# A rotated copy of the fields: pairs laid out as (field, repetition) and fetched in pieces of 32 and 8 fields

## The chip, the cores and the metric

The kernel runs on one core of a Trainium2 chip. The metric is the device time of one execution in microseconds (us), lower is better. Three runs of the kernel before stand beside a fourth, profiled execution, from which all durations below come.

## The reference

The input is a batch of 1024 samples with 39 categorical fields. Each field selects a row of 16 numbers of its table, which gives x0 with shape (1024, 39, 16). Three layers of a compressed interaction network follow:

```
z  = relu(einsum('bhd,bkd,hks->bsd', x0, xk, W) + b)     # xk = x0 in the first layer, s = 128
xk = z[:, :64]     # to the next layer (first two layers)
direct.append(z[:, 64:])     # the last layer gives all 128
```

The direct parts are summed over the 16 dimensions (256 values a sample), 16 dense values are appended, and a small network with 512, 256 and 1 outputs gives the result. All of it is in float32.

In this text layer 0 is the code's name for the first layer (the change's title counts it as layer 1), and layers 1 and 2 are the two behind it.

## The kernel before, in words

**Tiles.** A tile is 32 samples by 16 dimensions, 512 columns (2 KB a row). There are 32 tiles. The fields are padded to 40. The sum over pairs (h, k) is a matrix product with pairs on the partitions: VectorE multiplies left and right factors (`product`, L630), TensorE multiplies the products by weights (`whole`, L389) and adds them up in a PSUM bank per layer.

**Layer 0.** Both factors are x0, so a pair (h, k) and a pair (k, h) share a product, and `w0a + w0b` is their summed weight. Pairs are counted by the field h and the distance delta = (k - h) mod 40, which runs over 21 values. With 3 repetitions on the partitions and 7 chunks behind each other, partition r*40 + h, chunk c holds delta = 3c + r. The right factor `x0_rot` [120 partitions, 7 chunks, 512] at that place is x0's row h + 3c + r, and the left factor `x0_left` [120, 512] is row h. The chunks form two groups, 0 to 3 and 4 to 6, each with one product instruction and 4 or 3 matmuls.

**How the rows get there.** GpSimd gathers the table rows of a tile (ten indirect DMAs, L335), SyncE writes them into a DRAM buffer of 60 rows (40, and the first 20 again, `save_x0`, L257), waits, and reads them back in `rotate_x0`: `x0_left` (L266) with 3 repetitions as the leading count, and for each group three transfers into `x0_rot` (L272), one a repetition, with 40 fields as the leading count and rows of 2 KB. Before each group of a later tile it waits until VectorE has made the tile before's product of that group.

**Layers 1 and 2** have a left factor from `x0_spread` (five slices a tile, L279), and a right one from the output of the layer before: ScalarE writes it (`leave`, L823), saves it to DRAM on its own queue (L829), and SyncE reads it back, 64 rows of DRAM on 128 partitions in rows of 8 KB (L286 for layer 1, L298 for layer 2). Their products are partly split into a high and a low part (ScalarE L790 and L798, GpSimd L346, VectorE L647).

**Order.** Every engine has its order written out by hand, step by step. In step s layer 0 works on tile s, layer 1 on tile s-1 and layer 2 on tile s-2. SyncE's step is `rotate_x0(s+1)`, slices 0 and 1 of tile s, the spread of layer 1 (waits for its save), `save_x0(s+2)`, slices 2 to 4, the spread of layer 2. ScalarE copies the left factor from `x0_left` or a slice into PSUM (`take_slice`, L778 and L780) before VectorE's product. Semaphores tie the engines; the first product of layer 0 waits for `rot_landed[0]`, its slice for `left_landed`.

Of the kernel before, what the change touches and what calls it, by code (L numbers as in the profile page):

```python
# [21 lines left out]
COLS = BT * DIM  # L22
# [4 lines left out]
PADDED = 40  # L27
FETCHES = PADDED // QUAD
FETCH_SLOTS = 4


DELTAS = PADDED // 2 + 1
REP0 = 3
ROWS0 = REP0 * PADDED
CH0 = DELTAS // REP0
SAVED_ROWS = PADDED + PADDED // 2


R, C = 8, 16
# [96 lines left out]
def build(nc, table, ids, bases, w0a, w0b, w1, w2, w1s, w2s, biases, dense_t, wt1, wt1d, wt2, wt3, out):  # L136
    ctx = ExitStack()
    with ctx:
        def sb(name, shape, dt=F32):
            return ctx.enter_context(nc.sbuf_tensor(name, shape, dt))  # L140
# [4 lines left out]
        def sem(name):  # L145
            return ctx.enter_context(nc.semaphore(name))
# [16 lines left out]
        x0_left = sb("x0_left", [ROWS0, COLS])  # L163
        x0_rot = sb("x0_rot", [ROWS0, CH0, COLS])
# [43 lines left out]
        left_landed = sem("left_landed")  # L208
        rot_landed = [sem(f"rot{g}_landed") for g in range(GROUPS[0])]
# [31 lines left out]

        x0_dram = nc.dram_tensor("x0_dram", (TILES, SAVED_ROWS, COLS), F32, kind="Internal")
        x1_dram = nc.dram_tensor("x1_dram", (TILES, HALF, COLS), F32, kind="Internal")
# [5 lines left out]
        def _(sp):  # L249
            def save_x0(t):  # L250
# [3 lines left out]
                for first, n in ((0, FETCHES), (PADDED, FETCHES // 2)):  # L254
                    dst = bass.AP(x0_dram, (t * SAVED_ROWS + first) * COLS,
                                  [[DIM, P], [QUAD * COLS, n], [1, DIM]])
                    sp.dma_start(dst, gathered[:, slot, 0:n, :]).then_inc(x0_saved[t % 2], 16)  # L257

            def rotate_x0(t):
                sp.wait_ge(x0_saved[t % 2], 32 * (t // 2 + 1))  # L260
                for g in range(GROUPS[0]):
                    if t > 0:
                        sp.wait_ge(made[0, g], t)
                    if g == 0:
                        src = bass.AP(x0_dram, t * SAVED_ROWS * COLS, [[0, REP0], [COLS, PADDED], [1, COLS]])
                        sp.dma_start(x0_left[:], src).then_inc(left_landed, 16)  # L266
                    c0, n = chunks_of(0, g)[0], len(chunks_of(0, g))
                    for r in range(REP0):
                        rows = slice(r * PADDED, (r + 1) * PADDED)
                        src = bass.AP(x0_dram, (t * SAVED_ROWS + REP0 * c0 + r) * COLS,  # L270
                                      [[COLS, PADDED], [REP0 * COLS, n], [1, COLS]])
                        sp.dma_start(x0_rot[rows, c0:c0 + n, :], src).then_inc(rot_landed[g], 16)  # L272

            def spread_x0(t, slices):
                for i in slices:
                    if t >= 2:
                        sp.wait_ge(slice_made, SLICE_NUMBER[t, 2, i] + 1)
                    src = bass.AP(x0_dram, (t * SAVED_ROWS + i) * COLS, [[0, C], [NI * COLS, R], [1, COLS]])
                    sp.dma_start(x0_spread[:, t % 2, i, :], src).then_inc(slice_landed[t % 2][i], 16)  # L279
# [328 lines left out]
        def _(dve):  # L608
            def factors(s, layer, g, chunks):

                if layer == 0:
                    dve.wait_ge(rot_landed[g], 16 * REP0 * (s + 1))
                    rows, right = ROWS0, x0_rot[:, chunks[0]:chunks[-1] + 1, :]
                else:
                    dve.wait_ge((x1_landed, x2_landed)[layer - 1], 16 * (s - layer + 1))
                    j = chunks[0] % NJ
                    spread = x1_spread if layer == 1 or s == TILES + 1 else x2_spread
                    rows, right = P, spread[:, j:j + len(chunks), :]
                at = (s, layer, g if layer else 0)
                dve.wait_ge(slice_made, SLICE_NUMBER[at] + 1)  # L620
                bank = SLICE_BANK[at]
                return x0_slice[0:rows, bank:bank + 1, :].to_broadcast([rows, len(chunks), COLS]), right
# [89 lines left out]
            s = TILES  # L712
# [25 lines left out]
            s = TILES + 1  # L738
# [24 lines left out]
        def _(act):  # L763
            def take_slice(s, layer, g):
                if there(s, layer):
                    at, t = (s, layer, g), s - layer
                    bank, held = SLICE_BANK[at], SLICE_HELD[at]
                    if layer == 0:
                        act.wait_ge(left_landed, 16 * (t + 1))
                    else:  # L770
                        act.wait_ge(slice_landed[t % 2][g], 16 * (t // 2 + 1))
                    if held is not None:
                        if held[1:] in BY_VECTOR:
                            act.wait_ge(half_made[held[1:]], count_half(held, HALVES - 1))
                        else:
                            act.wait_ge(made[0, 1] if held[1] == 0 else made[held[1:]], count(held))
                    if layer == 0:
                        nc.scalar.copy(x0_slice[0:ROWS0, bank, :], x0_left[:]).then_inc(slice_made, 1)  # L778
                    else:
                        nc.scalar.copy(x0_slice[:, bank, :], x0_spread[:, t % 2, g, :]).then_inc(slice_made, 1)  # L780
# [120 lines left out]
            s = TILES  # L901
# [27 lines left out]
            s = TILES + 1  # L929
# [97 lines left out]
```

## Time and profile before

| | |
|---|---|
| median of 3 runs | 1250.85 us (1249.34 to 1254.85) |
| the profiled execution's own time | 1252.14 us |
| its span | 1250.3 us |
| TensorE busy | 1186.5 us, 95%, 4208 matmuls |
| VectorE / ScalarE / GpSimd busy | 1108.5 / 793.3 / 1042.8 us |
| SyncE's DMA queue | 177.15 MB, 60.0% of 16 engines' span |
| ScalarE's DMA queue | 12.14 MB, 3.7% |
| gathers | 2.64 MB, 2.0% |

The span runs from the first to the last instruction. Busy time of an engine is the time in which an instruction ran on it; TensorE's matmul ends are modelled. The share of a DMA queue is the time its packets took, of 16 DMA engines over the span. The granted clock is TensorE's, 1.00 for full speed.

### The profile page before, as it was taken

To read this page: it belongs to the slowest core of one execution; us is meant where nothing else is said; L and a number is where in the kernel's file an instruction comes from. 1 tells how busy PE (TensorE), PEld (TensorE's weight loads), DVE (VectorE), ACT (ScalarE), POOL (GpSimd) and SP (SyncE) were. 2 spreads that over 40 slices of the span, in tenths; PEclk is the share of its full clock that TensorE was granted. 3 is DMA by queue.
4 is the path that set the end of the run, shared out by engine and by line. 5 is a ranking of instruction groups with operands and counts; after the bars stand their busy time and mean duration, and the time that the engine had idled before them with its cause. 6 is when DMAs were issued, how large, how long until landed. Compare 5 with 4: busy or idle time off the path is not lost.

```text
span 1250.3 us, 12987 instructions
## 1 busy us (share of the span) xinstructions
PE 1186.5 (95%) x4208; PEld 791.9 (63%) x4208; DVE 1108.5 (89%) x744; ACT 793.3 (63%) x892; POOL 1042.8 (83%) x483
## 2 busy tenths in 40 slices
PE   0479999999999999999999999999999999999998
PEld 0146666666666666666666666666666666676765
DVE  1279999999999899899999998899999988999885
ACT  1147677666776675666676666667667666757653
POOL 6658999999999988888999988888999988756662
PEclk9789999999999999999999999999999999999999
DMA  7778767777767667667667765757776666665420
GB/s 206 152 173 188 167 169 167 170 163 167 165 158 178 161 148 155 143 153 174 165 160 178 169 144 143 173 145 166 169 167 161 163 158 158 152 148 136 112 44 1
DMA packets 144762, 192.75 MB, mean 154 GB/s; under 512 B 74738, under 2 KB 80182, under 8 KB 136246
## 3 DMA queue, kind: packets, MB, share of 16 engines
q1 hardware_dynamic: 128078, 177.15, 60.0%
q10 hardware_dynamic: 6376, 12.14, 3.7%
q0 software_dynamic: 10240, 2.64, 2.0%
q8 instruction: 33, 0.54, 0.2%
q14 instruction: 35, 0.29, 0.1%
HBM read 179.55 MB, written 12.32 MB: 153 GB/s over the span
## 4 chain that ended last, share of the span: by engine, by line
PE 92%; DMA 4%; DVE 1%; POOL 1%; issue 1%; ACT 1%; SPq 0%; DVEq 0%; ACTq 0%; POOLq 0%
PE z L389 32%; PE z L401 12%; PE z L403 12%; PE z L416 12%; PE z L425 7%; PE z L427 7%; PE z L436 7%; DMA x_spread<-x_dram 1%; DMA x_dram<-x 1%; DVE prod L630 1%; PE z L452 1%; DMA x_rot<-x_dram 1%; PE z L463 1%; POOL gathered L335 1%; PE z L454 1%
## 5 line engine op out<-in xcount | busy, mean ns | idle before, releaser
L346 POOL TENSOR_TENSOR lo<-prod,hi 128x2048 fp32r<-128x2048 f32 x159 | 735.8, 4628 | 108.3 <-ACT hi L790 68.1
L630 DVE TENSOR_TENSOR prod<-x_slice,x_spread 128x2048 f32<-128x2048 f32 x224 | 510.9, 2282 | 68.8 <-ACT x_slice L780 58.5
L389 PE MATMUL z<-prod,w_sb 128*128 128x512 f32 (+1 forms) x960 | 439.4, 599 | 49.4 <-DVE prod L630 49.4
L790 ACT CAST hi<-prod 128x2048 fp32r<-128x2048 f32 x160 | 305.0, 1906 | 123.0 <-DVE prod L630 122.1
L335 POOL DMA_INDIRECT gathered<-table,idx x320 | 306.8, 959 | 80.5 <-issue 66.7
L389 PEld LDWEIGHTS z<-prod,w_sb 128*128 128x128 f32 (+1 forms) x960 | 184.3, 192 | 234.9 <-issue 223.6
L401 PE MATMUL z<-hi,w_lo 128*128 128x512 f32 x640 | 257.0, 402 | 10.3 <-ACT hi L790 10.3
L403 PE MATMUL z<-hi,w_hi 128*128 128x512 f32 x640 | 254.9, 398 | 0.0
L647 DVE TENSOR_TENSOR half_lo<-half_prod,half_hi 128x1024 fp32r<-128x1024 f32 x192 | 233.1, 1214 | 13.5 <-ACT half_hi L798 11.4
L798 ACT CAST half_hi<-half_prod 128x1024 fp32r<-128x1024 f32 x192 | 194.6, 1013 | 77.8 <-DVE half_prod L639 71.7
L639 DVE TENSOR_TENSOR half_prod<-x_slice,x_spread 128x1024 f32<-128x1024 f32 x192 | 235.1, 1224 | 1.3
L780 ACT COPY x_slice<-x_spread 128x512 f32<-128x512 f32 x320 | 188.0, 588 | 26.1 <-DVE prod L630 12.6
L416 PE MATMUL z<-lo,w_hi 128*128 128x512 f32 x640 | 187.6, 414 | 0.2 <-POOL lo L346 0.2
L425 PE MATMUL z<-half_hi,w_lo 128*128 128x512 f32 x384 | 177.3, 462 | 0.0
L630 DVE TENSOR_TENSOR prod<-x_slice,x_rot 120x2048 f32<-120x2048 f32 x64 | 128.9, 2014 | 30.0 <-DMA x_rot<-x_dram 30.0
L427 PE MATMUL z<-half_hi,w_hi 128*128 128x512 f32 x384 | 151.6, 395 | 0.0
L401 PEld LDWEIGHTS z<-hi,w_lo 128*128 128x128 f32 x640 | 121.4, 190 | 45.3 <-issue 10.1
L416 PEld LDWEIGHTS z<-lo,w_hi 128*128 128x128 f32 x640 | 120.3, 188 | 41.6 <-issue 14.8
L403 PEld LDWEIGHTS z<-hi,w_hi 128*128 128x128 f32 x640 | 121.4, 190 | 28.9
L436 PE MATMUL z<-half_lo,w_hi 128*128 128x512 f32 x384 | 132.9, 427 | 0.0
L427 PEld LDWEIGHTS z<-half_hi,w_hi 128*128 128x128 f32 x384 | 72.3, 188 | 29.6 <-issue 15.1
L425 PEld LDWEIGHTS z<-half_hi,w_lo 128*128 128x128 f32 x384 | 72.2, 188 | 29.5 <-issue 15.1
(41 smaller groups left out, 346.1 us busy)
## 6 DMA issues: line engine op xcount, KB each, us to landing
x_spread<-x_dram SPq DMA_DIRECT2D x64, 1024.0 KB, 7.2
x_spread<-x_dram SPq DMA_DIRECT2D x160, 256.0 KB, 5.6
x_rot<-x_dram SPq DMA_DIRECT2D x96, 320.0 KB
x_rot<-x_dram SPq DMA_DIRECT2D x96, 240.0 KB
x_dram<-x ACTq DMA_DIRECT2D x64, 128.0 KB, 6.2
x_left<-x_dram SPq DMA_DIRECT2D x32, 240.0 KB
gathered<-table,idx POOLq DMA_INDIRECT x320
x_dram<-gathered SPq DMA_DIRECT2D x32, 80.0 KB
```

The source lines that it names most:

```text
L335: pool.indirect_dma_start(gathered[:, slot, k, :], None, table, bass.IndirectOffsetOnAxis(idx[:, t * FETCHES + k:t * FETCHES + k + 1], 0)) ...
L346: nc.gpsimd.tensor_tensor(lo[:, slot], prod[:, PROD_SLOT[at]], hi[:, slot], ALU.subtract).then_inc(lo_made[layer, g], 1)
L389: mm = nc.tensor.matmul(z[layer][:], w, prod[0:rows, slot, k, :], start=(start and k == 0), stop=(stop and c == chunks[-1]))
L401: nc.tensor.matmul(z[layer][:], w_lo[layer][:, n, :], hi[:, slot, k, :], start=(start and k == 0), stop=False)
L403: mm = nc.tensor.matmul(z[layer][:], w_hi[layer][:, n, :], hi[:, slot, k, :], start=False, stop=False)
L416: mm = nc.tensor.matmul(z[layer][:], w_hi[layer][:, n, :], lo[:, slot, k, :], start=False, stop=(stop and k == WIDTH - 1))
L425: nc.tensor.matmul(z[layer][:], w_lo[layer][:, n, :], half_hi[:, half, k, :], start=False, stop=False)
L427: mm = nc.tensor.matmul(z[layer][:], w_hi[layer][:, n, :], half_hi[:, half, k, :], start=False, stop=False)
L630: nc.vector.tensor_tensor(prod[0:ROWS0 if layer == 0 else P, slot, 0:len(chunks), :], left, right, ALU.mult).then_inc(made[layer, g], 1)
L639: nc.vector.tensor_tensor(half_prod[:], left, right, ALU.mult).then_inc(half_made[layer, g], 1)
L647: nc.vector.tensor_tensor(half_lo[:, half], half_prod[:], half_hi[:, half], ALU.subtract).then_inc(half_lo_made[layer, g], 1)
L790: nc.scalar.copy(hi[:, slot], prod[:, PROD_SLOT[at]]).then_inc(hi_made[layer, g], 1)
```

## The change

The pairs are laid out differently. Partition h*3 + r, chunk c now holds delta = 7r + c, so that the chunks of a partition are consecutive rows of the DRAM buffer: one piece of 8 KB in group 0 and of 6 KB in group 1, where there were 2 KB pieces. The fields are fetched in two parts, 32 and 8 (96 and 24 partitions), for `x0_rot` as for `x0_left`, whose leading count becomes the number of fields. SyncE's transfers a tile are, in order, x_left (32 fields), x_rot group 0 (32), x_left (8), x_rot group 0 (8), and behind the second wait x_rot group 1 (32 and 8): six, where there were seven. The bytes are the same. The two waits count two transfers each. The weights are permuted on the host in the same way.

```
+FIELD_PARTS = ((0, 32), (32, 8))
...
-                    if g == 0:
-                        src = bass.AP(x0_dram, t * SAVED_ROWS * COLS, [[0, REP0], [COLS, PADDED], [1, COLS]])
-                        sp.dma_start(x0_left[:], src).then_inc(left_landed, 16)
                     c0, n = chunks_of(0, g)[0], len(chunks_of(0, g))
-                    for r in range(REP0):
-                        rows = slice(r * PADDED, (r + 1) * PADDED)
-                        src = bass.AP(x0_dram, (t * SAVED_ROWS + REP0 * c0 + r) * COLS,
-                                      [[COLS, PADDED], [REP0 * COLS, n], [1, COLS]])
-                        sp.dma_start(x0_rot[rows, c0:c0 + n, :], src).then_inc(rot_landed[g], 16)
+                    for h, m in FIELD_PARTS:
+                        rows = slice(h * REP0, (h + m) * REP0)
+                        if g == 0:
+                            src = bass.AP(x0_dram, (t * SAVED_ROWS + h) * COLS, [[COLS, m], [0, REP0], [1, COLS]])
+                            sp.dma_start(x0_left[rows, :], src).then_inc(left_landed, 16)
+                        src = bass.AP(x0_dram, (t * SAVED_ROWS + h + c0) * COLS,
+                                      [[COLS, m], [CH0 * COLS, REP0], [1, n * COLS]])
+                        sp.dma_start(x0_rot[rows, c0:c0 + n, :].rearrange("p c n -> p (c n)"), src).then_inc(
+                            rot_landed[g], 16)
...
-                    dve.wait_ge(rot_landed[g], 16 * REP0 * (s + 1))
+                    dve.wait_ge(rot_landed[g], 16 * len(FIELD_PARTS) * (s + 1))
...
-                        act.wait_ge(left_landed, 16 * (t + 1))
+                        act.wait_ge(left_landed, 16 * len(FIELD_PARTS) * (t + 1))
...
-        c, r = divmod(delta, REP0)
+        r, c = divmod(delta, CH0)
...
-                w0a[r * PADDED + h, c] = w0[h, k]
+                w0a[h * REP0 + r, c] = w0[h, k]
                 if delta:
-                    w0b[r * PADDED + h, c] = w0[k, h]
+                    w0b[h * REP0 + r, c] = w0[k, h]
```

## Rows read from the trace of the kernel before

**Rows 1.** Four stretches: length, busy (instructions) of PE, PEld, DVE, ACT, POOL; PEclk, DMA share, GB/s.
```profile
0.00:38.00 38.00, 0.00 (x0) 0.00 (x0) 8.44 (x5) 5.57 (x4) 26.22 (x30) 1.00 0.69 192
38.00:95.60 57.60, 38.15 (x92) 20.32 (x92) 28.44 (x18) 18.71 (x23) 32.63 (x27) 0.82 0.77 168
95.60:1150.00 1054.40, 1054.33 (x3771) 707.39 (x3772) 992.92 (x666) 713.47 (x804) 929.09 (x416) 1.00 0.69 161
1150.00:1250.30 100.30, 94.00 (x346) 64.22 (x344) 78.66 (x57) 55.52 (x62) 54.89 (x12) 0.98 0.25 58
```
**Rows 2.** Waits, whole span: who waited for whom, us in total, times, longest.
```profile
PE z L389 <- DVE prod L630: 49.4, 3, 38.1
...
DVE prod L630 <- DMA x_rot<-x_dram: 30.0, 3, 15.2
...
ACT x_slice L778 <- DMA x_left<-x_dram: 12.6, 1, 12.6
```
**Rows 3.** Chain that ended last, in order of time: start us, us, what.
```profile
47.16 7.84 DMA x_dram<-x
55.01 9.18 DMA x_spread<-x_dram
78.15 5.49 DMA x_dram<-x
83.70 5.01 DMA x_spread<-x_dram
```
**Rows 4.** Short stretches, columns as in rows 1: the DMA share is the last but one.
```profile
24.70:25.00 0.30, 0.00 (x0) 0.00 (x0) 0.00 (x0) 0.00 (x0) 0.27 (x1) 1.00 0.24 82
26.00:28.00 2.00, 0.00 (x0) 0.00 (x0) 0.00 (x0) 0.00 (x0) 1.39 (x3) 1.00 0.70 183
...
80.00:84.00 4.00, 4.00 (x13) 2.16 (x12) 2.46 (x2) 0.64 (x2) 2.94 (x4) 1.00 0.25 74
86.00:88.00 2.00, 2.00 (x9) 1.31 (x7) 2.00 (x2) 0.10 (x1) 1.39 (x3) 1.00 1.04 266
```
**Rows 5.** Timeline of VectorE and SyncE's queue: start, us, instruction, idle before and releaser.
```profile
22.77 0.83 SPq L266 DMA_DIRECT2D x_left<-x_dram  x1
...
35.64 2.29 DVE L630 TENSOR_TENSOR prod<-x_slice,x_rot 120x2048 f32<-120x2048 f32 x1 [15.23 <-DMA x_rot<-x_dram]
...
36.24 1.07 SPq L257 DMA_DIRECT2D x_dram<-gathered  x2
40.05 0.72 SPq L266 DMA_DIRECT2D x_left<-x_dram  x1
40.80 3.19 SPq L272 DMA_DIRECT2D x_rot<-x_dram  x6
...
64.21 2.29 DVE L630 TENSOR_TENSOR prod<-x_slice,x_spread 128x2048 f32<-128x2048 f32 x1 [7.46 <-DMA x_spread<-x_dram]
...
91.30 2.29 DVE L630 TENSOR_TENSOR prod<-x_slice,x_spread 128x2048 f32<-128x2048 f32 x1 [2.59 <-issue]
```
**Rows 6.** DMA queues of 25:34, 8:12 and 86:89 us: packets, MB, share of 16.
```profile
q1 hardware_dynamic: 880, 1.71, 64.5%
...
q10 hardware_dynamic: 216, 1.55, 99.0%
...
q1 hardware_dynamic: 94, 0.77, 105.2%
```
**Rows 7.** Issue to landing of the saves (L829), then of layer 2's spreads (L298).
```profile
DMA to landing us min/median/max: 2.2/6.2/7.8
...
DMA to landing us min/median/max: 6.9/7.2/8.0
```
**Rows 8.** Timeline of one steady step: ScalarE's save, SyncE's spread, VectorE's product of layer 1.
```profile
538.33 0.45 ACTq L829 DMA_DIRECT2D x_dram<-x  x1
...
546.74 0.51 SPq L286 DMA_DIRECT2D x_spread<-x_dram  x1
...
558.16 2.28 DVE L630 TENSOR_TENSOR prod<-x_slice,x_spread 128x2048 f32<-128x2048 f32 x1
```

## The prediction

> **What bounds the kernel now.** I read the span in four stretches first [rows 1]. From 95.6 to 1150 us TensorE is busy 1054.33 of 1054.40 us, at full granted clock. Nothing that only makes data arrive earlier can shorten that stretch: its work and its order stay the same. The last 100.3 us hold 6.3 us of idle TensorE, with the DMA share down at 0.25 and no rotated rows left to fetch. What remains is the start: 38.0 us without a matmul, then 57.6 us with 38.15 us of matmuls, so 57.5 us of idle TensorE. The waits [rows 2] say what for: VectorE stood idle 30.0 us on x_rot in three waits, ScalarE 12.6 us on x_left in one, and TensorE 49.4 us on VectorE's products in three. The chain in order of time [rows 3] gives the links behind the first wait of 15.2 us: 7.84 us of saving layer 1's output, 9.18 us of spreading it, and 5.49 us of saving it for the second tile. So the change must be priced on four DMA links of the ramp (x_rot and these three), and everywhere else by whether it makes something late. The granted clock was 0.82 in that second stretch [rows 1], so some of its matmuls ran at the lower level; its waits end on VectorE and not on matmuls, so I count nothing for a clock that might come back sooner or later.
>
> **Why those links are long.** The busy share of the 16 DMA engines [rows 4] is 0.24 while only x_left (issued first, leading count 3) can be moving, 0.70 while x_rot's pieces (leading count 40) run beside the gathers and 1.04 under spreads, whose leading count is 16. Three of 16 is 0.19, ten of 16 is 0.63: I read that a transfer runs on as many engines as its leading count divides into, and that x_left sits on three engines which also carry their tenth of x_rot. In 80 to 84 us the share is 0.25 again: the same few engines are still draining tile 2's rows while the others have nothing.
> The Trainium skill ("DMA: Bandwidth & Descriptors", section on why a DMA increments its semaphore by 16) has the largest count up to 16 that divides the slowest dimension of both sides, on the lowest-numbered engines. It would give the new pieces 16 and 8 engines; the shares above agree with its 3, 10 and 16.
>
> **The change, part by part.** Layer 0's work on the engines is untouched: the same products on 120 partitions, the same matmuls, the same bytes. Host code only permutes w0a and w0b, the two weight transfers keep their shape. Cost 0.
>
> Load per engine before, for one tile: x_left 240 KB on 3 engines is 80 KB each; x_rot group 0 is 3 x 320 KB on 10 engines, 96 KB each; group 1 is 3 x 240 KB, 72 KB each. The worst three engines carry 248 KB, of which 176 KB must pass before group 0 is complete. After: the 32-field pieces have 96 partitions, the 8-field pieces 24. If a 32-field piece runs on 16 engines and an 8-field piece on 8 (an estimate from the shares; 10 engines would be the worst case for the former), x_left is 12 + 6 KB on the worst eight, group 0 is 48 + 24 KB, group 1 is 36 + 18 KB: 144 KB, of which 90 KB before group 0 is complete.
>
> *Link A, first x_rot.* SP issues x_left at 22.77 us and VectorE starts the first product at 35.64 us [rows 5]. Traffic is visible from about 24.5 us, so 176 KB took 11.1 us on the worst engines, 15.9 KB per us, gathers included. At that rate 90 KB take 5.7 us and the product starts at 30.2: 5.4 us earlier. Bounds for what an engine moves [rows 6]: from 25 to 34 us, 880 packets of nearly all 2 KB in 0.645 x 16 x 9 = 92.9 us of engine time, 1.71 MB, 18.4 KB per us; in the 8 KB spreads 0.77 MB in 1.052 x 48 us, 15.3; in the weight loads 1.55 MB in 0.99 x 64 us, 24.5. Scaling 15.9 by 15.3/18.4 gives 6.8 us and a gain of 4.3; at 24.5 it is 3.7 us and a gain of 7.4. I take 5.4, the kernel's own net rate. The larger rows therefore earn nothing in my sum; the spread over engines does.
> The Trainium skill (same page, specifications table) puts the size from which a transfer runs at line rate at 512 bytes. By that rule 2 KB rows are already good and the sum stands; the 24.5 above is the one row that disagrees, and it is not of this access pattern.
>
> *Issue time.* SP issues 6 transfers a tile instead of 7: one x_left more (0.72 us), two x_rot fewer of 3.19/6 = 0.53 us [rows 5]. That is -0.3 us, and SP waits elsewhere anyway: 0. What is late next at A is x_left: its 8-field part now stands behind the first 768 KB. It is third in line, at 66 of 90 KB, so it lands 1.5 us before the rows, and the 0.6 us slice copy is hidden. Without that cover it would cost 0.6 us.
>
> *Link B, saving x1 of tile 0.* It took 7.84 us; over 64 such saves the landing is 2.2 to 7.8 us, median 6.2 [rows 7]. A save is 8 KB an engine, so it is not its own size that makes it long but what stands in front of it on the loaded engines. Before, tile 1's rows were issued at 40.05 and the save came at 47.16. After, the save comes at 41.8. Tile 1's rows may move up too: they follow the saving of tile 1's fields, issued at 36.24 when its gather was seen, and that gather shared engines with tile 0's rows. If they stay at 40.05, the save meets nearly the whole ring and gains 0; if they move up by as much as 4 us, a ring of 176 KB (144 and 32 of slices) begun near 37.5 is at 15.9 KB per us done by 48.6, and the save meets half of it. I take 5.5, the save at 78.15 which also met a half-drained ring, so 2.3 us gained; the upper bound is 5.6, a save at the least landing.
> The Trainium skill (same page, queues, rings and completion order) lets an engine alternate between queues packet by packet. Four packets a save would then wait for four others: 2.2 + 4 x 0.1 = 2.6 us, not the 7.84 of the row, so the trace speaks against it here. With 8 KB packets of 0.54 us it would give 4.4 us and 3.4 gained instead of 2.3.
>
> *Link C, spreading x1 of tile 0.* 9.2 us from the issue at 55.01 to VectorE at 64.21, behind a backlog that still had the slices of tile 0. The same spread at 83.70 started with clear queues and reached VectorE at 91.30: 7.6. The landing of the layer-2 spread is 6.9 to 8.0 [rows 7]. After the change the backlog is gone by the issue: 1.6 us gained, bounds 0 and 2.3. Late next: the slices 2 to 4 and tile 2's saving, queued behind on SP; they shorten with it.
>
> *Link D, saving x1 of tile 1.* 5.49 us at 78.15, with the loaded engines busy until 84 [rows 3, 4]. After, 176 KB at 15.9 finish 5 to 6 us sooner, near 78, and the save would take 2.2 to 5.5. VectorE stood idle 2.59 us before the product that waits for it [rows 5], which caps the gain at 2.6. I take 2.0, bounds 0 and 2.6.
>
> **Sum.** 5.4 + 2.3 + 1.6 + 2.0 = 11.3 us. Against the profiled execution (span 1250.3, own time 1252.14, so 1.8 around) that is a span of 1239.0. The median of the runs shown, 1250.85, is 1.3 below the profiled one; the forecast against it is 1239.5. Lower bound of the sum: 4.3; upper: 7.4 + 5.6 + 2.3 + 2.6 = 17.9, though B, C and D share one backlog and can't all be at their best.
>
> **Rivals.**
> 1. *Only the first wait shrinks.* B to D are hidden by something equally late: the gather of tile 1, or 8 KB packets that hold the save as long as 2 KB ones did. For: tile 1's fields were saved only at 36.24 [rows 5], 13.5 us after tile 0's rows were asked for, and nothing in the change touches the gathers. Against: a share of 0.25 for 4 us [rows 4] shows a few engines as the last. 1250.85 - 5.4 = 1245.4.
> 2. *The balance does not come about.* If the new pieces run on few engines or the aggregate rate falls as more engines read, x_rot lands as before. For: at share 1.04 the 16 engines move 266 GB/s, only 16.6 an engine. Against: that is still above the 183 of the old rows. 1250.
> 3. *The long steady stretch begins to wait: slower.* In one steady step the save of x1 is issued at 538.33, its spread at 546.74 (8.4 us), VectorE needs it at 558.16 [rows 8]; with 7.2 us of landing there are 4.2 us to spare. If the save waits for a whole ring of 8 KB pieces, 176 KB at 15.9 is 11.1 us + 2.2 = 13.3 instead of 8.4, which is 0.7 us beyond the slack. Times 30 steps that is 21 us, less 5.4 at the start: 1266. It decides once a save passes 12.6 us. Against: the worst engines have 248 KB in front of them now and the longest save is 7.8.
> 4. *Large rows move faster.* At 24.5 KB per us, A gives 7.4 and the backlogs vanish: about 1235.
>
> **Chances.** Forecast 0.47 (its own range 1236 to 1243), only the first wait 0.25, no balance 0.09, slower 0.09, faster rows 0.10. The range for 8 in 10 is 1233.5 to 1248. Taking 0.5% (6.3 us) as what a measurement here can tell from no change, faster means below 1244.6: forecast and rival 4, and half of rival 1, which sits on the border: 0.69. Within: 0.22. Slower: 0.09.
>
> **What would show it.** In the profile after: the DMA share near 1 just after 25 us and no tail near 0.22; first product near 30 us instead of 35.64, the wait for x_rot at 10 us; the save of tile 0 near 42 us at 5 to 6 us; the first full stretch of TensorE beginning near 84 instead of 95.6; the steady stretch still without idle TensorE. Wrong would be: a first product before 28.5 or after 33 (A), saves still at 7.8 (B), a start of the full stretch that moved by no more than the first product did (rival 1), or TensorE waiting for VectorE after 100 us (rival 3).

## The result, and the profile after

The changed kernel takes 1247.62 us (median of 20 runs, 1244.46 to 1249.79) against 1251.13 us (20 runs, 1248.70 to 1254.85). The ratio is 0.9968, 95% interval 0.9959 to 0.9978: 3.5 to 4 us faster. On two later chips it was 0.9958 (0.9945 to 0.9972) and 0.9955 (0.9940 to 0.9969). The forecast was 1239.5, with a range from 1233.5 to 1248. The gain is real, but a third of what was expected, and it lies in the class that the prediction called "within" and gave 0.22. Two single runs far above all others (1535.63 us, of before on the second of these chips, and 4291.54 us, of woven_20) are left out of the ratios.

Four stretches, cut as in [rows 1] (columns the same), from the profile after. Its own time is 1244.46 us, the fastest of the 20 runs.

```profile
0.00:34.80 34.80, 0.00 (x0) 0.00 (x0) 8.42 (x5) 5.57 (x4) 23.90 (x27) 1.00 0.76 207
34.80:90.50 55.70, 37.18 (x92) 19.99 (x92) 28.45 (x18) 18.72 (x23) 34.94 (x30) 0.82 0.82 177
90.50:1150.00 1059.50, 1059.38 (x3793) 710.51 (x3794) 999.48 (x670) 717.64 (x808) 931.84 (x416) 1.00 0.72 161
1150.00:1242.60 92.60, 86.16 (x325) 58.97 (x323) 72.13 (x53) 51.63 (x58) 50.79 (x11) 1.00 0.22 53
```

The long stretch is full as before, 1059.38 of 1059.50 us. It begins at 90.5 instead of 95.6. What the change gains lies ahead of it. Its waits, answering to [rows 2]:

```profile
PE z L393 <- DVE prod L634: 43.7, 3, 34.9
...
DVE prod L634 <- DMA x_rot<-x_dram: 23.6, 2, 12.0
...
ACT x_slice L782 <- DMA x_left<-x_dram: 14.2, 2, 12.4
```

The chain's links, answering to [rows 3] (start, us, what):

```profile
24.46 7.91 DMA x_rot<-x_dram
...
43.44 8.99 DMA x_dram<-x
52.45 6.90 DMA x_spread<-x_dram
78.37 5.78 DMA x_spread<-x_dram
```

The save of tile 0's x1 became longer, 8.99 us instead of 7.84. The spread behind it became shorter, and the save of tile 1's x1 has left the chain. The DMA share (last but one) in short stretches answers to [rows 4]:

```profile
26.00:28.00 2.00, 0.00 (x0) 0.00 (x0) 0.00 (x0) 0.00 (x0) 1.39 (x3) 1.00 1.09 263
28.00:30.00 2.00, 0.00 (x0) 0.00 (x0) 0.00 (x0) 0.00 (x0) 1.70 (x2) 1.00 1.03 188
34.00:36.00 2.00, 1.11 (x2) 0.62 (x3) 1.90 (x2) 0.00 (x0) 1.61 (x2) 1.00 0.12 12
76.00:78.00 2.00, 2.00 (x7) 0.95 (x5) 1.97 (x2) 0.00 (x0) 1.39 (x3) 1.00 0.04 4
```

The balance did come about: a share near 1 where 0.70 was, and 0.12 and 0.04 in stretches where a few engines might still have been draining. The rows of VectorE and SyncE's queue, answering to [rows 5]:

```profile
22.36 0.65 SPq L272 DMA_DIRECT2D x_left<-x_dram  x1
23.06 0.59 SPq L275 DMA_DIRECT2D x_rot<-x_dram  x1
23.69 0.73 SPq L272 DMA_DIRECT2D x_left<-x_dram  x1
24.46 1.99 SPq L275 DMA_DIRECT2D x_rot<-x_dram  x3
...
32.45 4.15 DVE L634 TENSOR_TENSOR prod<-x_slice,x_rot 120x2048 f32<-120x2048 f32 x2 [11.98 <-DMA x_rot<-x_dram]
...
59.37 2.29 DVE L634 TENSOR_TENSOR prod<-x_slice,x_spread 128x2048 f32<-128x2048 f32 x1 [8.86 <-DMA x_spread<-x_dram]
...
77.11 1.23 DVE L643 TENSOR_TENSOR half_prod<-x_slice,x_spread 128x1024 f32<-128x1024 f32 x1
...
78.37 0.51 SPq L290 DMA_DIRECT2D x_spread<-x_dram  x1
...
86.19 2.29 DVE L634 TENSOR_TENSOR prod<-x_slice,x_spread 128x2048 f32<-128x2048 f32 x1 [2.04 <-issue]
...
90.56 0.47 PE L405 MATMUL z<-hi,w_lo 128*128 128x512 f32 x1 [2.59 <-ACT hi L794]
```

**How I measure the start from here on.** The first x_left is issued between 22.4 and 24.3 us from profile to profile, since the gathers before it vary. So times of the start are counted from that issue. *First product* is from there to VectorE's first product; *full* is from there to the matmul with which TensorE's full running begins (95.67 before, 90.56 after). *Save and spread* is from the issue of tile 0's x1 save to the issue of its spread, plus from there to VectorE's product on it. *Rest* is the span from the beginning of full running to the end. *Rate* is the mean GB/s from 2.5 to 6.5 us after the first x_left, with the share of the DMA engines in the same 4 us; rate / (16 x share) is then what one engine moves while it is busy. There is one profile of before and there are three of the changed kernel; its first product varies among these by 1.1 us, so smaller differences between single profiles show little.

```
kernel              first product   save + spread    full    rest     share, rate
before                  12.87       7.85 + 9.20     72.90   1154.63   0.71, 195
changed                 10.09       9.01 + 6.92     68.20   1152.04   0.96, 240
```

So of the 7.7 us between the two profiled spans, 4.7 are the start (72.90 - 68.20), 0.4 an earlier first issue, and 2.6 lie in the rest. The last goes with TensorE's clock. Here are the beginning of full running and a stretch of the tail of before, then the beginning of full running of after (columns as above, the granted clock is the last but two):

```profile
95.60:101.00 5.40, 5.33 (x13) 3.27 (x14) 5.40 (x4) 4.26 (x5) 5.17 (x2) 0.68 0.93 215
...
1199.40:1202.80 3.40, 3.18 (x8) 2.54 (x9) 3.40 (x3) 2.38 (x5) 3.18 (x1) 0.50 0.00 0
```
```profile
90.50:96.00 5.50, 5.45 (x18) 3.50 (x19) 5.50 (x4) 4.25 (x5) 5.30 (x2) 1.00 1.06 234
```

In the profile of before the clock fell to the lower level for 3.4 us (0.68 is the mean of the stretch) and 13 matmul records stand there; in that of after it stayed at 1.00 and there are 18. It fell once more in the tail of before, from 1199.4 to 1202.8 us, and not in that of after: two falls for 2.6 us. The changed kernel has runs of both kinds: of its 20, the ten with a mean clock of 0.989 or 0.990 lie between 1246.9 and 1249.8 us (median 1248.8), the ten with 0.992 or 0.993 between 1244.5 and 1248.8 (median 1245.5). The profile of after is one of the latter, and so it shows a gain twice that of the medians. Before has both kinds too. Split in the same way, the runs on the two later chips give the changed kernel 3.1 and 4.5 us in the group with the higher clock and 4.0 and 4.2 us in the other (2 to 14 runs a group): the gain of 3.5 is not the clock's.

### The profile page after: what moved, and what is told of

The parts are those of the page before. It is cut to its first block, busy times and chain, and to the rows that moved or that the text cites. A ratio compares the mean times of both kernels' runs of the same rounds, so it can differ in the third digit from the quotient of the medians.

```text
span 1242.6 us, 12955 instructions
## 1 busy us (share of the span) xinstructions
PE 1182.7 (95%) x4208; PEld 789.5 (64%) x4208; DVE 1108.5 (89%) x744; ACT 793.6 (64%) x892; POOL 1041.5 (84%) x483
## 4 chain that ended last, share of the span: by engine, by line
PE 88%; DMA 3%; DVE 3%; POOL 3%; issue 2%; ACT 1%; SPq 0%; DVEq 0%; ACTq 0%; POOLq 0%
PE z L393 31%; PE z L405 11%; PE z L420 11%; PE z L407 11%; PE z L429 7%; PE z L440 7%; PE z L431 7%; POOL lo L350 2%; DVE prod L634 1%; POOL gathered L339 1%; DMA x_spread<-x_dram 1%; PE z L456 1%; PE z L467 1%; DVE half_prod L643 1%; DMA x_dram<-x 1%
```

## The experiments

### Which part of the change gives what

**after_again**, the changed kernel beside the others. 

> The changed kernel once more, beside the other three. In its profile the first product came at 32.45 us instead of 35.64, the first save of x1 took 8.99 instead of 7.84 us, TensorE ran full from 90.5 instead of 95.7, and the median moved by only 3.5 us. Theory 1 (a ceiling on the total: once all 16 DMA engines run, each moves less) and theory 2 (8 KB pieces cost more per byte than 2 KB pieces) both expect the same again: first product 32.0 to 32.9, ratio 0.996 to 0.998.

Ratio 0.9958; first product 10.25, full 68.10. Its absolute 34.55 us for the first product missed the 32.0 to 32.9 expected, because the first x_left was only issued at 24.30. That is why the table counts from the issue.

**rows8k_one**: the new layout, one transfer for all 40 fields.

```
-FIELD_PARTS = ((0, 32), (32, 8))
+FIELD_PARTS = ((0, PADDED),)
```

> The new layout with its 8 KB pieces, but each transfer whole, 40 fields (x_left too): ten engines, 120 KB on each before group 0 is complete, nothing on the other six. Theory 1: ten engines keep the 15.9 KB per us they had, 7.5 us, first product near 32. Theory 2: they fall to the 11 KB per us seen after the change, 10.9 us, first product near 35. Ratio to before: theory 1 0.996 to 0.999, theory 2 0.999 to 1.003.

**split_2k**: the cut into 32 and 8, but 2 KB pieces.

```
+                        for r in range(REP0):
+                            src = bass.AP(x0_dram, (t * SAVED_ROWS + h + REP0 * c0 + r) * COLS,
+                                          [[COLS, m], [REP0 * COLS, n], [1, COLS]])
+                            sp.dma_start(x0_rot[h * REP0 + r:(h + m) * REP0:REP0, c0:c0 + n, :], src).then_inc(
...
-        r, c = divmod(delta, CH0)
+        c, r = divmod(delta, REP0)
```

> The same 32 and 8 fields on the same 16 and 8 engines and the same 90 KB on the worst engine, but in 2 KB pieces: delta = 3c + r as before, one transfer a repetition, so 14 transfers a tile. Theory 1: as the changed kernel, first product at 32 to 33. Theory 2: the 15.9 KB per us of before, first product at 30 to 30.5. The x1 save of tile 0 would be near 9 us by theory 1 and near 6 by theory 2.

**left_three**: the kernel before, x_left in three transfers of 40 fields.

```
-                        src = bass.AP(x0_dram, t * SAVED_ROWS * COLS, [[0, REP0], [COLS, PADDED], [1, COLS]])
-                        sp.dma_start(x0_left[:], src).then_inc(left_landed, 16)
+                        for r in range(REP0):
+                            src = bass.AP(x0_dram, t * SAVED_ROWS * COLS, [[COLS, PADDED], [1, COLS]])
+                            sp.dma_start(x0_left[r * PADDED:(r + 1) * PADDED, :], src).then_inc(left_landed, 16)
```

> The kernel before with one thing changed: x_left comes in three transfers of 40 fields, ten engines each, instead of one on three engines. 120 KB on the worst engine before group 0 is complete instead of 176. If x_left on three engines is what made the first wait, both theories have the first product near 32 at 15.9 KB per us, and most of the gain of the change is had here: ratio 0.996 to 0.998. If the wait came from the pieces of x_rot themselves, it stays at 35.6 and the ratio at 1.

```
kernel         ratio (95% interval)       first product   save + spread    full   share, rate
after_again    0.9958 (0.9945, 0.9972)       10.25        7.92 + 7.27    68.10    1.07, 251
rows8k_one     0.9934 (0.9919, 0.9950)        7.66        7.44 + 7.27    65.31    0.71, 260
split_2k       0.9944 (0.9930, 0.9957)        8.65        4.36 + 9.44    66.35    0.86, 236
left_three     0.9980 (0.9966, 0.9993)        9.82        8.43 + 11.35   71.99    0.71, 195
```

Theory 2 (8 KB pieces are dear) falls for whole transfers. With one piece of 40 fields the first product comes earliest, and ten engines move 260 GB/s where they moved 195 with 2 KB pieces. What favours theory 1 is that 16 engines together move no more (240 to 251) than ten do in one piece (260). That is no general limit of the 16 engines, which moved 1.55 MB of weights in 4 us [rows 6], 388 GB/s. And with 2 KB pieces 16 engines did move more than ten, 236 against 195 GB/s, each busy one the same 17.2. In the cut form 8 KB pieces were in fact the slower ones: split_2k has the changed kernel's bytes on the changed kernel's engines, and its first product comes at 8.65 where that kernel has 10.09 and 10.25 (and 9.17 in a third profile). Part of this can be that split_2k, with eight transfers for group 0, issues group 1 later. At 8.65 it lies between the two expectations, and its save of 4.36 us is shorter than either theory had it, with a spread that is longer by as much. The window of rows8k_one, to be held against the 1.09 and 1.03 above:

```profile
26.00:28.00 2.00, 0.00 (x0) 0.00 (x0) 0.00 (x0) 0.42 (x1) 1.39 (x3) 1.00 0.68 234
28.00:30.00 2.00, 0.00 (x0) 0.00 (x0) 0.00 (x0) 0.17 (x1) 1.70 (x2) 1.00 0.75 267
30.00:32.00 2.00, 0.00 (x0) 0.00 (x0) 0.52 (x1) 0.00 (x0) 1.39 (x3) 1.00 0.71 259
```

left_three shows a gain given back later. Its first product is 3.05 us earlier than before (12.87 to 9.82), but save and spread take 19.78 instead of 17.05, and 0.9 us are left of it.

### What the cut into two parts costs

**halves_20**: the changed kernel with two parts of 20 fields.

```
-FIELD_PARTS = ((0, 32), (32, 8))
+FIELD_PARTS = ((0, 20), (20, 20))
```

> The changed kernel with the fields in parts of 20 and 20 instead of 32 and 8: the same number of transfers and waits and the same 8 KB pieces, but every one on ten engines as in the whole transfers. Theory 3 (with 8 KB pieces, having all 16 engines at it makes each so slow that the total falls): first product 7.5 to 8.3 us after the first x_left is issued, as with 40 fields in one piece (7.66), ratio 0.993 to 0.995. Theory 4 (it is the cutting into two parts that costs, with x_left's second part behind the large ones): 9.5 to 10.3 us, as with 32 and 8 (10.1), ratio 0.995 to 0.998.

**after_g1_waits**: tile 0's group 1 only once group 0 has landed.

```
+                    if t == 0 and g == 1:
+                        sp.wait_ge(rot_landed[0], 16 * len(FIELD_PARTS))
```

> The changed kernel, but tile 0's group 1 is only issued once group 0 has landed. Theory 3a (the total is limited, and engines 8 to 15, done with group 0, take their share of it for group 1): the first product comes 7 to 8.5 us after the first x_left is issued instead of 10.1. Theory 3b (each engine is slow by itself with 8 KB pieces on all 16): it stays at 9.5 to 10.1. In both the second product is then later by 2 to 4 us, so the span says little.

The two parts of 20 gained nothing: ratio 0.9996 (0.9980 to 1.0013), first product 10.86, full 72.82, at 165 GB/s. Here is that rate in the profile of halves_20:

```profile
26.00:28.00 2.00, 0.00 (x0) 0.00 (x0) 0.00 (x0) 0.00 (x0) 1.39 (x3) 1.00 0.52 133
28.00:30.00 2.00, 0.00 (x0) 0.00 (x0) 0.00 (x0) 0.00 (x0) 1.55 (x2) 1.00 0.70 174
```

The same bytes on the same ten engines in the same 8 KB pieces, 3.2 us later than in one piece: theory 4. It also bears on theory 1. Ten engines at 165 GB/s are far below any ceiling seen here, yet a busy engine moves 14.9 GB/s, as in the changed kernel (15.6, 14.7 and 15.8 in its three profiles) and not as in one piece (22.9). So the slow engines of the changed kernel need no ceiling: the cut by fields goes with them on ten engines as on 16. after_g1_waits came out between its two expectations, 8.97, against 10.09, 10.25 and 9.17 in the changed kernel's three profiles. Group 1, with which engines 8 to 15 go on, may take up to about 1 us from group 0, but 8.97 is only 0.2 below the lowest of the three, so one profile does not show it, and it is not all of the wait. Its ratio was 0.9951 (0.9934 to 0.9968).

**woven_20** and **halves_20_again**: the two parts on every second partition, and once more on neighbouring ones.

```
-                        rows = slice(h * REP0, (h + m) * REP0)
+                        rows = slice(h // m, ROWS0, len(FIELD_PARTS))
...
-                w0a[h * REP0 + r, c] = w0[h, k]
+                w0a[(h % 20 * REP0 + r) * 2 + h // 20, c] = w0[h, k]
```

> Two parts of 20 fields as in the kernel that gained nothing (first product 10.86 us after the first x_left), same transfers, same ten engines, same 8 KB pieces and sources. Only the partitions differ: a part takes every second partition of 0 to 119 instead of the first or the last 60, and the weights are permuted to match. Theory 5 (what counts is how evenly the transfer that is under way covers the 128 partitions): the first product comes 7.5 to 8.5 us after the first x_left, as with one piece of 40 (7.66), TensorE runs full from 65 to 67 us after it instead of 72.8, ratio 0.993 to 0.996. Theory 4 (it is the cutting that costs, whatever the partitions): 10 to 11 us, 72 to 73.5, ratio 0.999 to 1.001.

> The two parts of 20 fields on neighbouring partitions once more, on the same chip as the woven ones. Both theories expect what it did: first product 10.5 to 11.2 us after the first x_left, ratio 0.998 to 1.001.

Woven: first product 10.40, full 69.78, ratio 0.9976 (0.9961 to 0.9991). Neighbouring: 11.35, 70.68, 0.9994 (0.9982 to 1.0006). Theory 5 asked for 7.5 to 8.5. The partitions make at most 1 us, and not the three.

**whole_40_again** (the edit of rows8k_one) and **after_third** (the changed kernel), on that chip too. 

> The 40 fields in one piece once more: the fastest so far in its profile's start (full running 65.3 us after the first x_left) and in its ratio (0.9934). If that was no luck of one chip, 64.5 to 67.5 us and a ratio of 0.992 to 0.995, below the changed kernel's beside it.

> The changed kernel a third time, beside the others. As before: full running 68 to 69 us after the first x_left, ratio 0.995 to 0.998. If the changed kernel is as fast as the one with 40 fields in one piece, the cut into 32 and 8 costs nothing and theories 4 and 5 lose their object.

One piece of 40: 0.9945 (0.9926 to 0.9964), first product again 7.66, full 65.05. That the two agree so closely is luck: rows8k_g1late and rows8k_warm below, whose transfers up to the first product are the same, have 7.81 and 8.51. The changed kernel: 0.9955 (0.9940 to 0.9969), 9.17, 67.99.

**evenodd_20**: the fields cut by parity. **same_rows**: one piece of 40, all fields' right factors read from field 0's rows.

```
# evenodd_20
+                        src = bass.AP(x0_dram, (t * SAVED_ROWS + h // m + c0) * COLS,
+                                      [[2 * COLS, m], [CH0 * COLS, REP0], [1, n * COLS]])
# same_rows
-                                      [[COLS, m], [CH0 * COLS, REP0], [1, n * COLS]])
+                                      [[0, m], [CH0 * COLS, REP0], [1, n * COLS]])
```

> Two parts of 20 fields, cut by parity: the even fields on partitions 0 to 59, the odd ones on 60 to 119. Same transfers, ten engines and 8 KB pieces as the two neighbouring parts (first product 10.9 and 11.4 us after the first x_left). Only the rows differ that the engines read at one time: neighbouring engines start 4 rows apart, as with 40 fields in one piece, instead of 2, so that their 8 KB pieces (4 rows) don't share rows. Theory 6 (pieces of two engines that share rows of the DRAM buffer at one time are slow to read): 7.5 to 8.7 us, full running 65 to 67.5 us after the first x_left, ratio 0.993 to 0.996. Theory 4 (the cut itself costs): 10.2 to 11.4 us, 69.5 to 73, ratio 0.998 to 1.000.

> The 40 fields in one piece, but the right factor of every field is read from field 0's rows: all ten engines read the same rows at one time. It computes other pairs than the reference. Theory 6: clearly slower than the 7.66 us with each its own rows, 10 us or more from the first x_left to the first product, and a share of the DMA engines above 0.75 at a lower rate. Theory 4: it stays at 7.5 to 8.5 us, as the transfers are the same in number and size.

11.49 and 8.26 us, 156 and 246 GB/s, and evenodd_20's ratio is 0.9996 (0.9985 to 1.0007). Theory 6 falls on both sides. Pieces that share no rows were as slow as those that do, and when all read the same rows (which computes other pairs than the reference) it was as fast as with rows of their own, within the 7.66 to 8.51 of these.

**reps_three**, **left_cut**, **lefts_first**: more transfers without cutting x_rot by fields, and the changed kernel with both x_left parts ahead.

```
# reps_three, on one piece of 40
+                        for r in range(REP0):
+                            src = bass.AP(x0_dram, (t * SAVED_ROWS + r * CH0 + c0) * COLS,
+                                          [[COLS, m], [1, n * COLS]])
# left_cut, on one piece of 40
+                            for q in (0, 20):
+                                src = bass.AP(x0_dram, (t * SAVED_ROWS + q) * COLS, [[COLS, 20], [0, REP0], [1, COLS]])
# lefts_first, on the changed kernel
+                    if g == 0:
+                        for h, m in FIELD_PARTS:
...
+                    for h, m in FIELD_PARTS:
```

> 40 fields on ten engines as in the fast kernel, the new layout and 8 KB pieces, but x_rot is cut into three transfers by repetition instead of coming in one: four transfers before group 0 is complete, as in the two parts of 20. Theory 7 (each transfer costs an engine some 1.7 us of its own, whatever is in it: 7.66 us with two transfers, 10.9 to 11.5 with four): the first product 10.5 to 11.5 us after the first x_left. Theory 8 (only the cut by fields costs, since x_left's second part stands behind large pieces and both parts wait for it): 7.5 to 8.6 us.

> 40 fields in one piece, but x_left alone in two parts of 20 fields, both ahead of x_rot: three transfers before group 0 is complete. Theory 7: 9.0 to 9.7 us from the first x_left to the first product. Theory 8: 7.6 to 8.1.

> The changed kernel with its order turned: x_left 32 and 8, then x_rot 32 and 8. Same four transfers. Theory 7: first product 9.2 to 10.3 us after the first x_left, as in its three profiles, though x_left's copy comes 2 to 3 us sooner than the 7.1 to 8.2 it took; ratio 0.995 to 0.998. Theory 8: 7.7 to 8.7 us, ratio 0.993 to 0.995.

First products 9.01, 9.01 and 9.37 us. Theory 8 wanted less than 8.7 in all three and has none. Theory 7 has left_cut and lefts_first, but four transfers in reps_three should have cost 10.5. What fits in these three is the issue on SyncE's queue:

```profile
22.71 0.89 SPq L272 DMA_DIRECT2D x_left<-x_dram  x1
23.66 3.69 SPq L276 DMA_DIRECT2D x_rot<-x_dram  x5
```

Five of reps_three's six take 3.69 us, 0.74 each, so group 0's third transfer is issued 2.4 us after the first x_left; with one piece x_rot is issued 0.94 us after it. The difference, 1.5, is about the 1.35 us that the first product came later. In left_cut x_rot is issued 0.80 us later (24.32 against 22.58, where one piece has 0.94), and 0.55 of its 1.35 us stay without a cause. In the changed kernel the last transfer of group 0 goes out 2.10 us after the first x_left [its row at 24.46 above], 1.16 us later than in one piece; of the 1.5 to 2.6 us by which its first product is later, the issue would thus be about half or more. lefts_first had x_left's copy at 3.62 us instead of 7.1 to 8.2 and the product no sooner than the best of the changed kernel's three, 9.17: x_left's place in the order was not what held it. Its ratio is 0.9962 (0.9944 to 0.9981).

The issue is no rule, though. split_2k has its first product at 8.65 us, and group 0's last transfer is the third of nine that it issues from 26.05 us on, 0.68 us each: about 4.8 us after the first x_left.

```profile
26.05 6.09 SPq L276 DMA_DIRECT2D x_rot<-x_dram  x9
```

So the time of the last issue delays the data only where what it brings is large or the engines have run dry; no run here separates the two.

For the parts of 20 the issue explains at most 1.6 of the 2.7 to 3.8 us. The rest goes with a lower rate (156 to 177 GB/s in four profiles) that no experiment here took away.

### What stands in front of the save

**rows8k_g1late**: one piece of 40, and tile 1's group 1 issued behind tile 0's spread.

```
                 if s + 1 < TILES:
-                    rotate_x0(s + 1)
+                    rotate_x0(s + 1, (0,) if s == 0 else (0, 1))
...
+                if s == 0:
+                    rotate_x0(1, (1,))
```

> The kernel with 40 fields in one piece, and one reordering in the first step: tile 1's group 1 is issued behind the spread of tile 0's layer-1 output, not before it. If what stands in front of the save and the spread makes these two long (7.4 + 7.3 us with 40 fields in one piece), 70 KB less on each of ten engines shortens them by 2 to 3.5 us: TensorE runs full from 62 to 63.3 us after the first x_left is issued instead of 65.3, and the ratio is 0.990 to 0.992. If the two are long for another reason, nothing moves, ratio 0.9935. What could be late instead is tile 1's group 1 itself, needed about 18 us after its old issue.

Save and spread took 5.73 + 7.40 = 13.13 us, against 14.71, 14.19 and 15.75 (rows8k_warm, below) in the profiles with the old order, 1.1 to 2.6 less, where 2 to 3.5 were expected. The save alone took 5.73 against 6.83 to 8.32; the spread stayed at 7.3 to 7.4. What is in front of the save does count. But full running began 64.76 us after the first x_left instead of 65.31 and 65.05. The next stretch, which takes 13.93 us in every other profile, took 14.91: VectorE now waited 0.59 us for the group moved back, and 0.20 for a slice. The gain was given back. The ratio is 0.9955 (0.9939 to 0.9971), no better.

### The clock at the beginning of full running

**rows8k_warm**: one piece of 40, with 14 extra matmuls in TensorE's gaps.

```
+            def warm(n):
+                for _ in range(n):
+                    nc.tensor.matmul(z[2][:], wt1_sb[:, 0, 0:P], wt1_sb[:, 1, :], start=True, stop=True)
...
+                warm({1: 5, 2: 2}.get(s, 0))
...
+                warm(7 if s == 0 else 0)
```

> The kernel with 40 fields in one piece, and 14 extra matmuls into an unused PSUM bank in TensorE's three idle stretches of the start (7 after tile 0, 5 and 2 before the first high part of the next two steps). It leaves nothing out. In the profiles so far the span is 1152.0 us from the start of full running where the granted clock does not fall afterwards (three kernels), and 1154.6, 1154.7 and 1156.5 where it does. If the fall at the start of full running makes that difference, this kernel has no stretch at half clock between 85 and 1190 us, its span from the start of full running is 1152 to 1153.5, and its median is 1 to 2.5 us below that of the kernel without the extra matmuls, unless they delay the first products, which would show as a later start. If the clock does not matter, the two medians agree.

Two stretches of this profile, at the beginning of full running and near the end, and two of rows8k_one, the same kernel without the extra matmuls:

```profile
91.80:97.80 6.00, 5.96 (x21) 3.91 (x22) 6.00 (x4) 4.25 (x5) 5.57 (x2) 1.00 0.88 227
1192.00:1198.00 6.00, 3.85 (x11) 2.83 (x10) 5.97 (x6) 4.98 (x6) 3.54 (x1) 0.72 0.00 0
```
```profile
90.50:93.90 3.40, 3.40 (x7) 1.74 (x6) 3.40 (x3) 2.26 (x3) 3.25 (x2) 0.50 0.90 199
1193.00:1196.40 3.40, 3.32 (x8) 2.70 (x9) 3.40 (x3) 2.37 (x4) 3.32 (x1) 0.50 0.00 0
```

The fall at the beginning is gone, the one in the tail is there in both kernels, and the rest is 1153.46 instead of 1154.67: 1.2 us for one fall of 3.4 us. All 19 profiles of this case say the same (falls counted from the beginning of full running on):

```
falls                              profiles   rest
none                                      8   1152.0 to 1152.1
one of 3.4 us                             3   1153.3 to 1153.5
two of 3.4 us                             5   1154.6 to 1154.7
one of 6.9 us, in the tail                2   1155.2
one of 3.4 us and one of 6.9              1   1156.5
```

The median of 1244.96 (ratio 0.9946, 0.9926 to 0.9966) is not below the 1244.38 and 1244.47 of the same kernel without the extra matmuls. Its start is why this is no test of the clock alone: full running began 67.89 us after the first x_left, 2.6 later than in rows8k_one. The first product was 0.85 later, which the extra matmuls can't have caused, as they come behind it, and the save took 0.88 longer; what they cost in the start stays open. Ahead of full running a lower clock costs nothing here: from VectorE's product on tile 0's spread to the next save 13.93 us pass in both kernels, with 3.4 us at the lower level in this one and 6.8 us in rows8k_one.

## Why the prediction was wrong, step by step

- **What bounds the kernel**: held. TensorE is full from 90.5 us on, and nothing behind that moved. Rival 3 (the steady stretch begins to wait) did not come. The median of all saves fell from 6.2 us [rows 7] to 4.0, that of the layer-2 spreads went from 7.2 to 7.3.
- **Link A, forecast 5.4, measured 2.8** (12.87 to 10.09; 2.6 and 3.7 in the other two profiles). This is the largest miss. The term that was mis-sized is the 5.7 us for the 90 KB on the worst engines at 15.9 KB per us. Counted as in the forecast, from 1.7 us after the first x_left on, they took 8.4 us, 10.8 KB per us. I had carried the old transfers' rate over to the new ones, as if neither the size of the pieces nor the cut by fields changed it. With 2 KB pieces on the same 16 and 8 engines the same bytes have their product at 8.65 (split_2k), 4.2 us earlier than before: there the count of bytes on the worst engine comes out within 1.2 us. In the form of the change they were slower, 9.17 to 10.25. What the runs leave as causes is the cut by fields, which goes with 12 to 16 GB/s for a busy engine where the uncut 8 KB pieces have 20 to 24, and group 1 beside group 0 (up to about 1 us by after_g1_waits); they are not separated.

  The issue, which I costed at 0, is a small term against before: group 0's last transfer goes out 2.10 us after the first x_left, and went out at 1.80 there. Only against one piece, with 0.94, does it count. Nor do the larger rows earn nothing: taking x_left off its three engines gave 3.05 us of the first product by itself (left_three), and with uncut 8 KB pieces on the same ten engines it was 5.2. That is the figure that I had put on the balance of 16.

  The Trainium skill ("DMA: Bandwidth & Descriptors", specifications table) has line rate from 512 bytes on. The step from 2 KB to 8 KB pieces, 195 to 260 GB/s on ten engines (246 in reps_three, with three transfers a group as before), disagrees here. Its rules for kernel authors in the same page advise against cutting one load into transfers to separate partition ranges, as they run one behind the other on the same engines; with 20 and 20 against 40 the runs agree, 3.2 us worse. I had weighed the first rule and not the second.
- **Link B, forecast 2.3, measured -1.2** (7.85 to 9.01; -0.1 and -0.9 in the other two). The step that failed is that tile 1's rows move up by 4 us. They moved up by 1.3 (40.05 to 38.71), while the save moved up by 3.7 (47.16 to 43.44), so it came 4.7 us behind them instead of 7.1 and met more of the ring, not less. That what stands in front lengthens a save is shown by rows8k_g1late; that it is all of the 1.2 here is argued. I had named that case and its value 0, and chose the other.
- **Link C, forecast 1.6, measured 2.3** (9.20 to 6.92; 1.9 and 1.5). Near in size. That the backlog was gone by then is argued: the later end of the save gave it more time to drain, so part of C is what B lost.
- **Link D, forecast 2.0, measured 0.5.** The wrong wait was priced. SyncE's issue of tile 1's spread comes 5.06 or 5.07 us after the save in every kernel but before, whatever the DMA engines did, even with their share at 0.04. In the rows after, VectorE's half product of layer 1 runs from 77.11 to 78.34 and the spread is issued at 78.37: SyncE waits for the half product because the spread overwrites what it reads. In before the half product ended at 83.18, by its row here, and the save at 83.64, which is 78.15 + 5.49 [rows 3]. So 0.5 us was all there was to win.

```profile
81.95 1.23 DVE L639 TENSOR_TENSOR half_prod<-x_slice,x_spread 128x1024 f32<-128x1024 f32 x1
```

- **Sum**: 2.8 - 1.2 + 2.3 + 0.5 = 4.4; another 0.5 us came from TensorE's first 14 matmuls and ScalarE (9.09 to 8.55 us up to the save) and 0.2 were lost in tile 1's spread (7.60 to 7.82). That is the 4.7 of the start; the medians show 3.5. The time came out 2.2 us above rival 1 (only the first wait shrinks, 1245.4). Its figure for the first wait was too large as well, while C made up for B.
- **What the clock does once TensorE runs full** I did not price; I had only counted nothing for the stretch before, which held. It does not come from the change, but with 1.2 to 1.4 us for each fall of 3.4 us, and 3.3 us between the medians of the two kinds of run, it is as large as the effect.

**A version that does better.** All 40 fields in one transfer, the new layout kept: 1244.38 and 1244.47 us, ratios 0.9934 and 0.9945 to before, beside 0.9958 and 0.9955 for the changed kernel on the same two chips. Its start is 2.8 and 2.9 us shorter than that of the changed kernel beside it. The intervals of the ratios overlap, so that it is better than the changed kernel rests on both pairs and on the starts rather than on one interval.

**What stays open.** Why two parts of 20 fields move 156 to 177 GB/s where one piece of 40 moves 246 to 270. The partitions (at most 1 us), shared rows, and the number and order of transfers were tried; a single cause was not found. How much of the changed kernel's first wait is this, how much is group 1 beside group 0 and how much a common limit near the 240 to 270 GB/s can't be separated either.

## What to carry to other kernels

When the transfers of a load get another form, do not carry the old ones' rate per engine over: here a busy engine moved 17 GB/s in 2 KB pieces, 20 to 24 in 8 KB pieces and 12 to 16 in the same 8 KB pieces once the transfer was cut by fields, so that 16 engines moved no more than ten. Before a wait is counted as shortened, look for the second condition of the same issue: the buffer that it overwrites may come free only a moment earlier. And where a kernel is full for 85% of its span, count the start from a fixed event in each profile, or a 2 us shift of something else hides the effect.

## What was unexpected of the hardware

- Rates in the 4 us after the first rows start: ten engines with 2 KB pieces 195 GB/s (two kernels), sixteen with 2 KB pieces 236 (split_2k), ten with 8 KB pieces in one transfer 246 to 270 (five kernels) and 213 in left_cut, where it is issued 0.8 us later, sixteen with 8 KB pieces 227 to 253, ten with two transfers of 20 fields 156 to 177.
- By these rates and shares a busy engine moved 17.2 to 17.4 GB/s in 2 KB pieces (ten engines or sixteen), 19.9 to 24.1 in 8 KB pieces not cut by fields (seven profiles), 14.7 to 16.0 in the changed kernel's cut (five) and 12.2 to 14.9 in parts of 20 (four).
- The transfers are issued at 0.45 to 0.53 us each in x_rot's old form (2.67 and 3.19 us for six), 0.59 to 0.78 in the new ones; x_left takes 0.60 to 0.89 where one transfer repeats rows, and 0.35 where it doesn't (left_three, 1.04 us for three).
- The granted clock fell to its lower level for 3.4 us at the beginning of full running in eight profiles, with 2.78 to 3.52 us of idle TensorE just ahead of it (3.14 in before, 3.39 in after_again, 2.78 and 3.00 in one piece of 40), and not in ten with 1.84 to 2.69 (2.59 in after, 2.61 in split_2k, 2.69 in left_three, 1.95 in woven_20). The idle time alone doesn't decide it: rows8k_g1late had 3.12 us of it and no fall.
